# Second cross attention: the scores of two heads issued together, behind the even step's projections

**Trace summary.** The page is one execution under the profiler, slowest core; times in us unless marked ns, Lnnn a source line. Parts: engine busy times, 40 slices in busy tenths (PEclk is TensorE's granted clock), DMA queues, the critical chain, the costliest instruction groups (busy, mean ns, idle before and its releaser), DMA issues. The chain is left out here.

```text
span 1164.6 us, 20925 instructions
## 1 busy us (share of the span) xinstructions
PE 1019.9 (88%) x6998; PEld 785.5 (67%) x6998; DVE 601.9 (52%) x1782; ACT 537.7 (46%) x1019; POOL 342.9 (29%) x365
## 2 busy tenths in 40 slices
PE   1888989899989899787799999996489899899985
PEld 1665757576757575553599999995366677677764
DVE  4223345444535343437456655662257767757673
ACT  3344343434343333101155656562267777667672
POOL 1000001212121202305244444444776435530100
PEclk9989989899989898988899999997579999989996
DMA  7994000101000000042267667652121011100000
GB/s 230 103 295 146 1 19 1 51 6 50 10 28 9 33 3 35 34 150 108 84 207 216 206 213 218 206 169 89 45 69 42 24 51 36 54 18 18 0 10 19
DMA packets 79901, 96.24 MB, mean 83 GB/s; under 512 B 9024, under 2 KB 69872, under 8 KB 79840
## 3 DMA queue, kind: packets, MB, share of 16 engines
q1 hardware_dynamic: 62432, 68.60, 20.7%
q0 software_dynamic: 6144, 16.34, 4.4%
q10 hardware_dynamic: 11264, 10.49, 2.6%
HBM read 60.21 MB, written 35.64 MB: 82 GB/s over the span
## 5 line engine op out<-in xcount | busy, mean ns | idle before, releaser
L805 ACT ACTIVATE a_probs<-a_scores 128x1024 f32<-128x1024 f32 x64 | 65.5, 1025 | 176.6 <-PE a_sums L945 176.1
L1877 ACT ACTIVATE area<-area,c_max_neg 128x256 f32<-128x256 f32 x256 | 116.5, 508 | 41.4 <-DVE c_max_neg L1804 40.0
L676 DVE TENSOR_SCALAR a_probs<-a_probs 128x1024 f32<-128x1024 f32 x64 | 45.1, 704 | 174.4 <-ACT a_probs L805 174.0
L1804 DVE CUSTOM_DVE_ANT_0 area<-c_scores,rel_bias 128x256 f32<-128x256 f32 x256 | 97.6, 419 | 67.7 <-PE c_scores L2004 47.5
L2013 PE MATMUL c_turn<-ident,area 128*128 128x128 f32 x512 | 87.3, 295 | 5.9 <-ACT area L1877 5.1
L366 POOL DMA_INDIRECT scratch_xe<-area,r_send_index x64 | 67.0, 1047 | 82.9 <-DVE r_send_index L334 59.1
L940 PE MATMUL a_pv<-a_probs,a_v 128*64 128x256 f32 x512 | 75.3, 418 | 13.8 <-ACT a_oT L810 13.7
L1411 PE MATMUL m_h<-m_xeT_hi,m_w_hi 128*128 128x320 f32 x256 | 80.0, 313 | 3.7 <-DVE m_xeT_lo L1270 3.7
L2013 PEld LDWEIGHTS c_turn<-ident,area 128*128 128x128 f32 x512 | 56.1, 145 | 35.1 <-issue 16.7
L1413 PE MATMUL m_h<-m_xeT_hi,m_w_lo 128*128 128x320 f32 x256 | 79.7, 311 | 0.0
L1412 PE MATMUL m_h<-m_xeT_lo,m_w_hi 128*128 128x320 f32 x256 | 79.7, 311 | 0.0
(11 more groups left out here) (289 smaller groups left out, 2707.9 us busy)
## 6 DMA issues: line engine op xcount, KB each, us to landing
m_w<-in_L_ffn_w SPq DMA_DIRECT2D x96, 256.0 KB, 3.9
scratch_xe<-a_zeros SPq DMA_DIRECT2D x40, 256.0 KB, 3.4
m_xe<-scratch_xe SPq DMA_DIRECT2D x32, 256.0 KB, 2.6
scratch_oe<-m_oe ACTq DMA_DIRECT2D x32, 256.0 KB, 4.3
scratch_rel<-a_prep SPq DMA_DIRECT2D x1, 4088.0 KB, 42.8
rel_bias<-scratch_rel SPq DMA_DIRECT2D x1, 3072.0 KB, 12.6
x_all<-in_x SPq DMA_DIRECT2D x8, 256.0 KB, 3.0
a_cin<-in_ctx SPq DMA_DIRECT2D x8, 256.0 KB, 3.5
```

The costliest lines, as they stand in the source:

```text
L805: nc.scalar.activation(probs[:, g % 2], ps_scores[:, g % 2], ACT.Exp, scale=SC).then_inc(exp_ready, 1)
L1804: nc.vector.tensor_tensor_reduce(s_neg[:, h % 2, t, :], ps_scores[:, h % 2, t, :], rel_bias[:, h, (1 - t) * P:(1 - t) * P + S], 1.0, 3.0e3 ...
L1877: nc.scalar.activation(probs[:, h % 2, t, :], s_neg[:, h % 2, t, :], ACT.Exp, bias=max_neg[:, h % 2, t:t + 1], scale=-1.0).then_inc(probs_ ...
```

**Old kernel.**

- median of 3 runs: 1161.85 us (1161.79 to 1163.77)
- the profiled execution's own time: 1166.37 us
- its span: 1164.6 us
- TensorE busy: 1019.9 us (88%)
- VectorE busy: 601.9 us (52%)
- ScalarE busy: 537.7 us (46%)
- c_scores matmuls (L2004), busy: 66.1 us, x256
- c_turn transposes (L2013), busy: 87.3 us, x512
- c_scores, idle before them: 3.3 us
- bias add (L1804), idle before it: 67.7 us, mostly for the scores

**Reference program.**

```python
q = proj(query, Wq, bq); k = proj(key, Wk, bk); v = proj(value, Wv, bv)
scores = jnp.einsum('bhqd,bhkd->bhqk', q, k) * SCALE + rel_bias(rel, s)[None]
p = jax.nn.softmax(scores, axis=-1)
x = jnp.einsum('bhqk,bhkd->bhqd', p, v)
x = x.transpose(0, 2, 1, 3).reshape(b, s, H * DK)
return x @ Wo + bo
...
x = x + jnp.tanh(g_xattn[1]) * _L1_xattn_ref(_layernorm(x), ctx_1024, ctx_1024, ...)
x = x + jnp.tanh(g_ffn[1]) * _L1_ffn_ref(_layernorm(x), L1_ffn_weight)
```

**Change tried.** The scores of heads h and h + 1 are issued together, in the order of query tile and then of row half, once in two steps. They stand at the end of the even step, behind its values, turning and projections, and wait for the bias add of head h + 1 (before: of head h, two heads back from each).

```diff
             def scores(b, p, h):
-                m, at = h // 2, slice(64 * (h % 2), 64 * (h % 2) + 64)
-                pe.wait_ge(biased, T * heads(b, h - 2))
+
+                m = h // 2
+                pe.wait_ge(biased, T * heads(b, h - 1))
                 for t in range(T):
-                    ins = nc.tensor.matmul(ps_scores[:, h % 2, t, :], stacked["q"][p][at, m, t * P:(t + 1) * P], stacked["k"][p][at, m, :],
-                                           start=True, stop=True)
-                ins.then_inc(scores_ready, 1)
+                    for k in range(2):
+                        at = slice(64 * k, 64 * k + 64)
+                        ins = nc.tensor.matmul(ps_scores[:, k, t, :], stacked["q"][p][at, m, t * P:(t + 1) * P], stacked["k"][p][at, m, :],
+                                               start=True, stop=True)
+                        if t == T - 1:
+                            ins.then_inc(scores_ready, 1)
...
-                    if h + 2 < H:
-                        scores(b, p, h + 2)
-                    elif more:
-                        if h + 2 == H:
-                            emptied("q0")
-                            emptied("k0")
-                        scores(b + 1, 1 - p, h + 2 - H)
                     if h >= 2:
                         values(b, p, h - 2)
...
                     turn_probs(b, h)
                     for name, ahead in uses_at(h, more, behind):
                         use(name, b + 1 if ahead else b - 1, 1 - p)
+                    if h % 2 == 0:
+                        if h + 2 < H:
+                            scores(b, p, h + 2)
+                        elif more:
+                            emptied("q0")
+                            emptied("k0")
+                            scores(b + 1, 1 - p, 0)
...
             scores(0, 0, 0)
-            scores(0, 0, 1)
             slots(pe, slot)
```

**After the run.** The kernel now needs 4.6% more time.

The changed kernel takes 1213.9 us (1211.94 to 1220.58) against 1161.82 us before: a ratio of 1.0455, 95% interval 1.041 to 1.0499, so it is 52 us slower. The forecast was 1175 us, 1159 to 1190: the right direction, a quarter of the size (13 of 52 us).

What follows compares the result with a forecast made beforehand. TensorE was taken to set the pace in the second cross attention. Waits less the pairing's saving gave +1.8 us for each of six full batches (11 us), plus 2 us for the last: 1175 us, between 1159 and 1190.

Steps and rivals of the forecast that it cites:

- The saving, 0.43 us for a pair of heads: Second cross attention, TensorE: four score matmuls take about what two take now, saving some 3.4 us for a batch of 16 heads.
- With further queueing on ScalarE and VectorE, estimated at 0.7 us, the sum is +1.8 us for each of six full batches: Each full batch: 1.5 + 1.1 + 1.9 + 0.7 - 3.4 = +1.8 us, 11 us over six.
- the exponentials, ahead of the turning: Scores to exponentials take 2.4 us; only the odd step covers this now, so TensorE waits, 1.5 us for a batch.
- the context load: Batch start: it waits for the last residual add, behind the next batch's first bias add and later scores, about +1.1 us.
- the normalization, ahead of the turning of o: VectorE's normalization of x (L1723, 1.95 us) now stands between head 4's scores and its bias add, +1.9 us.
- The two long chains: Chains through the context load and through the normalization of x get longer with later scores: about +1.1 and +1.9 us.
- The last batch +2 us: Last batch: little to project, so the shorter lead shows in nearly every pair, +2 us.
- The way to the other side: Saving stands, new waits fall into TensorE's existing waits (context load, normalization): batch gains about 1.5 us, kernel 1151 us; faster 0.22.

**Why the prediction was right in its direction and wrong in its size.**

**The main cause.** The change issues the scores of two heads at once, at the end of the even step, behind that step's turning and projections. The new place leaves too little work of TensorE between a head's scores and its turning, and it delays what VectorE and ScalarE do behind the scores. TensorE waits, in short pieces, several times a batch: it is without a matmul for 43.5 of 240 us, where it was for 19. Then its granted clock falls from 2.4 to 1.2 GHz, for some 86 of these 240 us, where it was 19. Moving the scores there without pairing them made the kernel 96 us slower (ratio 1.0819); pairing them at the old place made it 20.8 us faster (ratio 0.9824); both together, the change, cost 52 us.

**The saving, 0.43 us for a pair of heads: right.** The prediction took it that matmuls in the two halves of the rows work side by side, so that four take what two took. They do: four hold TensorE for 0.43 us until the turning starts (1004.58 to 1005.01 with pairing alone), and two did before. The Trainium skill, "TensorE: Matmul & The Clock Gate", section "The mechanism" under the packing of small matmuls, says that matmuls in different row groups overlap; the trace agrees with this 0.43 us.

**"With further queueing on ScalarE and VectorE, estimated at 0.7 us, the sum is +1.8 us for each of six full batches": the step that failed.** The sum has no term for TensorE's clock. Over five full batches in a row the mean length of a batch, from the transposes of its context to the next, is 39.3 us before and 47.4 us after the change (880.63 to 1077.23 and 878.70 to 1115.75 us): a batch lost 8.1 us, not 1.8. One batch of each kernel in stretches, in us:

| stretch of a batch | before | change | change, TensorE kept busy |
|---|---|---|---|
| context turned to scores behind the k projection | 7.40 | 12.30 | 7.38 |
| to the turning of o | 3.70 | 4.20 | 5.90 |
| to the sign-weight product | 20.49 | 23.49 | 21.98 |
| to the next context turned | 7.35 | 8.20 | 7.90 |
| sum | 38.94 | 48.19 | 43.16 |
| mean of five batches | 39.3 | 47.4 | 43.7 |

The batches begin at 996.66, 1022.69 and 966.68 us; the first and the last ran at full clock throughout. In the last column 52 transposes a batch were added at three waits of the changed kernel, and the clock stayed at full from 880 to 1120 us: the mean batch got 3.7 us shorter (47.4 to 43.7), and the whole kernel went from 1213.9 to 1197.28 us, though it had more to do. The clock shows most plainly in the first row, the work that follows the wait at the batch's start: 12.30 us at half clock, 7.38 us at full. Without any added work the changed kernel shows the same: its batch at 1070.88 us, with a mean clock of 0.90, took 44.87 us, and that at 1022.69 us, with 0.78, took 48.19 us.

**The waits themselves: their sum about right, their parts not.** What TensorE waited for from 880 to 1120 us, and how much more that makes for a batch (the figure after times 47.4/240, less the figure before times 39.3/240), beside the term of the prediction:

| TensorE waits for | before | change | more for a batch | predicted |
|---|---|---|---|---|
| the exponentials, ahead of the turning | 4.1 | 13.4 | 2.0 | 1.5 |
| the context load | 7.4 | 12.0 | 1.2 | 1.1 |
| the normalization, ahead of the turning of o | 6.2 | 6.1 | 0.2 | 1.9 |
| other results of VectorE and ScalarE, and banks | 0.9 | 11.0 | 2.0 | 0.7 |
| sum | 18.6 | 42.5 | 5.4 | 5.2 |

That the sums agree is partly luck: two terms are off by more than 1 us, in opposite directions. The queueing was sized at 0.7 us and came to 2.0; 0.96 us of it is the wait for the low part of x3 and 0.8 us that for one bank, in every batch. With 5.4 us of waits more and an estimated 3.4 us saved (eight pairs of 0.43 us), some 6 of the 8.1 us are left for work at half clock.

How a batch's loss divides between clock and waits is thus bounded and not settled. The clock's share is at least the 3.7 us that came back with the added transposes, which outlast some of the waits. By this account it is at most those 6 us, since a wait that slow work now covers would show at full clock, as the normalization's does. The windows allow no more than 7.1 us: a batch spent some 17.3 us at half clock after the change and 3.1 before, and that costs at most half of it (16 transposes took 3.52 us there and 1.90 us at full clock). Extra transposes in the kernel before, which would tell their own cost, were not tried.

The Trainium skill's page "TensorE: Matmul & The Clock Gate" says in the section "What's actually happening" that the clock is gated by how busy TensorE has been recently, and in "A second HAM failure mode: psum-queue depth-cycling" that frequent short idles between groups of matmuls can bring it down. The trace agrees: single waits here are at most 2.6 us, and the clock fell from 1.00 to 0.50 after slices in which TensorE was busy 1.20 and 0.32 of 2 us.

**The two long chains: the right mechanism, one size right.** The prediction gave +1.1 us for the context load, which stands behind the last residual add and that behind the next batch's scores. From the sign-weight product to the context's turning it is 8.20 us now (1062.68 to 1070.88) and was 7.35 us (1028.25 to 1035.60), +0.85; over five batches the means are 8.0 and 7.1 us. It gave +1.9 us for the normalization of x between the scores and the bias add. From the scores behind the k projection to the turning of o it is 5.59 us (1079.95 to 1085.54), against 3.70 us before (1004.06 to 1007.76), +1.9; but that is the one batch of five whose k projection ended at full clock. In the other four it is 4.2 to 4.4 us, against 2.8 to 3.7 in the five before: at half clock the projection takes longer, and more of the normalization runs beside it. One remark on the first: issuing the load ahead of the store gained nothing (1213.13 us), since TensorE then waits up to 2.3 us for the bank of q3 instead. A step's banks are emptied behind later heads' bias adds and exponentials, so late scores delay them all.

**"The last batch +2 us" and the range.** From the third-last sign-weight product to the end it is 55.7 us before (1108.94 to 1164.6) and 64.0 us after (1154.78 to 1218.8), +8.4 us, at a mean clock of 0.84 and 0.71. There too the clock was not in the sum. The range, 1159 to 1190 us, held only sums at the clock of before, which was 0.96 in the mean from 880 to 1120 us; that is why 1213.9 lies outside.

**The way to the other side, that the new waits fall into time in which TensorE waited already: did not come.** The time without a matmul rose from 19 to 43.5 us in 240. By the prediction's own terms it would have given 3.4 - 1.5 - 0.7 = 1.2 us a batch rather than the 1.5 stated.

**What to carry to other kernels.**

When two things are changed at once, how instructions are grouped and where they stand, price them apart: here pairing the scores is worth -21 us alone and moving them to the end of the step +96 us alone. Work that the other engines wait for now (scores) belongs ahead of work whose result is needed later (projections), even where both must be issued in the same step. And when a change adds waits to a TensorE that is nearly always busy, add a term for its clock: look in the trace of before whether the clock fell after similar waits, and what the matmuls behind it cost at half speed. Here it could be seen there: behind a wait of 1.7 us the clock fell at 1037 us, and from the context's transposes to the scores behind the k projection that batch took 11.27 us instead of 7.40 (1035.60 to 1046.87).

**What the runs showed of the hardware.**

Added work can make a kernel faster: 52 extra transposes a batch kept the granted clock at 1.00 from 880 to 1120 us and took 16.6 us off the time. No single long pause is needed for the clock to fall: it fell in the last of three waits of 0.96, 0.80 and 2.56 us (ahead of 1062.68, 1067.07 and 1070.88 us), and again behind waits of 1.45 and 2.40 us (ahead of 1082.48 and 1085.54 us), with matmuls between them. The length of one wait does not decide it: in the kernel before, the clock fell behind a wait of 1.7 us (ahead of 1035.60 us) and stayed at 1.00 behind one of 1.6 us (ahead of 1007.76 us). At half clock the 16 transposes of the value parts took 3.52 us instead of 1.90. Four matmuls of 64 rows by 256 columns in opposite halves of the array's rows, issued alternately, held TensorE for 0.43 us, as long as two in one half did.
